# A decoder layer on one core: small matmuls moved to halves of TensorE's columns, with the order of all engines written anew

## The chip, the cores and the metric

The kernel runs on one core of a Trainium2 chip. The metric is the device time of one execution in microseconds (us). Runs of one kernel agree here within about 0.05%.

## The reference

128 sequences of 64 tokens of width 128 (`x`, and a context of the same shape), all in float32, go through three parts, each with a residual and a layer norm:

```python
# 1: linear attention with positive features (2 heads of 64, 128 features), then an MLP
qp = exp(z_q - max) / sqrt(M) + eps;  kp = exp(z_k - max) / sqrt(M) + eps   # z from x, Wq, Wk, omega
out_t = sum_{s<=t} (qp_t . kp_s) v_s / sum_{s<=t} (qp_t . kp_s)             # within a sequence
h = norm(x + out @ Wo);  x1 = norm(x + relu(h @ W1 + b1) @ W2 + b2)
# 2: retention over the context: turned queries and keys, a decay in place of a softmax
scores = (qh @ kh.T) * decay;  x2 = norm(x1 + scores @ (ctx @ Wv))
# 3: a recurrence over the 128 sequences, c of shape (64, 128)
f = sigmoid(x2_t @ wf + c @ uf + bf);  i = sigmoid(x2_t @ wi + c @ ui + bi)
g = tanh(x2_t @ wc + c @ uc + bc);     c = f * c + i * g
out = norm(x2 + tanh(x2 @ wo + c_final @ uo + bo))
```

## The kernel before, in words

The 8192 tokens are cut into 32 blocks of 256 tokens (two tiles of 128 tokens, four sequences). Every engine has its own program: a list of small steps, written out by hand for the first and last blocks and as a loop body, unrolled three times, for the blocks between. In one turn of the body TensorE works on six blocks at once: block `i` is projected, `i - 1` is in attention, `i - 2` in the MLP, `i - 3` in retention, `i - 4` and `i - 5` in the recurrence. Each step waits on semaphores of other engines and counts one up. Nothing reorders steps at run time, so a step that waits holds up all that stands behind it on its engine.

The steps that the change touches most, with the lines of the profile:

- `gate_matmul` (line 409): one product of the recurrence, a 128x128 weight with the 64 columns of `state`. A step of the recurrence (`step0_` to `step3_cand` and `_gates`, one per sequence of the block) has three of them. ScalarE then takes three tanh, VectorE three small operations (`cell_in`, `cell_keep`, `cell_state`, lines 2060 to 2270), and only then the next step can begin. The last step's state must be there before `gates_of_x_lo` of the next block.
- `attention_scores0` and `1` (552, 560): four 128x128 products a block; `mask_scores` on VectorE (2095) takes them from PSUM and puts zeros where a key is later or belongs to the tile's other sequence.
- `retained_values` (567): two products `ctx @ Wv`. `retention_scores` (719): two products; `decay_scores` (2281) multiplies them by the decay.
- `second_layer0` and `1` (667, 701): eight products of the MLP's second layer.

These operands are float32; the profile has two weight loads and two matmuls for each such product, called passes here. `three` (403 to 405) splits an operand in a high and a low part and runs three single passes, with 256 or 512 moving columns. `keep_warm` runs matmuls whose result nobody reads, at both ends of the program. PSUM has eight banks, given to the steps by hand (`Z`, `VQ`, `HID`, `ASC` and so on); a bank is used by several steps of a turn.

Of the kernel before, what the change touches and what calls it, by code (L numbers as in the profile page):

```python
# [12 lines left out]
P = 128  # L13
SEQS, SEQ, D = 128, 64, 128
TOKENS = SEQS * SEQ
T = 2
# [38 lines left out]
def program(nc, x_rows, x_cols, ctx_cols, weights, out_bias, consts, out):  # L55
# [19 lines left out]
    with ExitStack() as ctx:  # L75
# [38 lines left out]

        def turned(table):

            return c(table).unsqueeze(1).broadcast_to([P, STEPS, SEQ])
# [82 lines left out]
        def gate(g, k):  # L200
# [16 lines left out]
         cand2_mm, gates2_mm, cand3_mm, gates3_mm, omega0_mm, omega1_mm, value_w1_mm, beta_mm) = (  # L217
# [5 lines left out]
                             "value_w1_mm", "beta_mm"))  # L223
# [5 lines left out]
         tanh_f3_a, qk_hi_a, omega_hi0_a, omega_hi1_a, value_hi_a) = (  # L229
# [6 lines left out]
                             "value_hi_a"))  # L236
# [4 lines left out]
         qs_v, rw_v, s2_v, s2st_v, s2mv_v, x2_v, cell_keep0_v, state0_v,  # L241
         cell_in1_v, cell_keep1_v, state1_v, cell_in2_v, cell_keep2_v, state2_v, cell_in3_v, cell_keep3_v,
         state3_v, omega_lo1_v, value_lo_v, state_2, warm_v) = (
# [5 lines left out]
                             "cell_keep0_v", "state0_v", "cell_in1_v", "cell_keep1_v", "state1_v", "cell_in2_v",  # L249
                             "cell_keep2_v", "state2_v", "cell_in3_v", "cell_keep3_v", "state3_v", "omega_lo1_v",  # L250
                             "value_lo_v", "state_2", "warm_v"))

        (xlo_p, uve_p, urs_p, xb_p, s1ve_p, s1rs_p, x1lo_p, qT_p,
         clo_p, kc_p, ks_p, s2ve_p, s2rs_p, x2lo_p, x2all_p) = (
            sem(n) for n in ("xlo_p", "uve_p", "urs_p", "xb_p", "s1ve_p", "s1rs_p",
                             "x1lo_p", "qT_p", "clo_p", "kc_p", "ks_p", "s2ve_p",
                             "s2rs_p", "x2lo_p", "x2all_p"))
# [14 lines left out]
        def _(sp):  # L272
# [16 lines left out]

            def load_x_attn(b):  # L290
# [7 lines left out]
            def load_ctx(b):  # L298

                if live(b - 1):  # L300
                    sp.wait_ge(v_mm, b)
                if live(b - 1):
                    sp.wait_ge(clo_p, b)
                sp.dma_start(ctxT[:], ctx_cols[bass.ds(b, 1), :, :].rearrange("o p n -> (o p) n")).then_inc(ctx_in, 16)

# [6 lines left out]
            def load_xT(b):  # L312

                if live(b - 1):
                    sp.wait_ge(xlo_p, b)
                sp.dma_start(xT[:], x_cols[bass.ds(b, 1), :, :].rearrange("o p n -> (o p) n")).then_inc(xT_in, 16)

            def body(i):

                load_x_attn(i - 2)  # L320
                load_ctx(i - 3)
                load_x_mlp(i - 2)
                load_xT(i)
# [9 lines left out]
            load_x_mlp(0)  # L333
            load_xT(2)
            load_x_attn(1)
            load_ctx(0)
            load_x_mlp(1)
            load_xT(3)
            with sp.Fori(4, 25) as i:
                body(i)  # L340
            load_x_mlp(23)
            load_ctx(22)
            load_xT(25)
            load_x_attn(23)
            load_x_attn(24)
            load_xT(26)
            load_x_attn(25)
            load_ctx(23)
            load_x_mlp(24)
            load_ctx(24)  # L350
            load_x_mlp(25)
            load_xT(27)
            load_x_mlp(26)
            load_xT(28)
            load_x_attn(26)
            load_ctx(25)
            load_x_attn(27)
            load_xT(29)
            load_x_attn(28)
            load_x_mlp(27)  # L360
            load_ctx(26)
            load_ctx(27)
            load_x_attn(29)
            load_x_mlp(28)
            load_xT(30)
            load_x_mlp(29)
            load_xT(31)
            load_x_attn(30)
            load_ctx(28)
            load_x_mlp(30)  # L370
            load_ctx(29)
            load_ctx(30)
            load_x_attn(31)
            load_ctx(31)
            load_x_mlp(31)
# [16 lines left out]
        def _(pe):  # L392
# [66 lines left out]
            def beta_part():  # L459
# [4 lines left out]
                mm.then_inc(beta_mm, 1)  # L464
# [52 lines left out]
            def step1_cand(b):  # L517

                pe.wait_ge(state0_v, b + 1)
                gate_matmul(2, 1).then_inc(cand1_mm, 1)  # L520

            def step1_gates(b):

                gate_matmul(0, 1)
                gate_matmul(1, 1).then_inc(gates1_mm, 1)

            def turn_features1(b):

                pe.wait_ge(exp1k_a, b + 1)
                for j in range(4):  # L530
                    mm = pe.transpose(FEAT_T[1][:, j * P:(j + 1) * P], feat[:, 1, j * M:(j + 1) * M], ident)  # L531
                mm.then_inc(feat_T1, 1)

            def retention_output(b):

                pe.wait_ge(rv_a, b + 1)
# [2726 lines left out]
```

## Time and profile before

| | us |
|---|---|
| three runs | 557.41 to 557.71, median 557.58 |
| the profiled execution | 556.94 |
| its span, first to last instruction | 555.1 |
| TensorE (PE) busy | 534.9 (96%) |
| weight loads (PEld) busy | 500.0 (90%) |
| VectorE (DVE) busy | 462.7 (83%) |
| ScalarE (ACT) busy | 441.4 (80%) |
| GpSimd (POOL) busy | 323.5 (58%) |

Matmuls are pipelined, and a matmul counts as busy until its modelled end; so a busy PE row says that there was always a matmul in flight, and the distance from one start to the next says how fast they go. A weight load runs beside the matmul ahead of it. The page gives the granted clock as full up to its last slice.

### The profile page before, as it was taken

How to read it: one execution, taken by the hardware profiler on the slowest of the kernel's cores; microseconds unless marked ns; L12 is line 12 of the kernel's file. 1: busy time of each engine (PE TensorE's matmuls, PEld its weight loads, DVE VectorE, ACT ScalarE, POOL GpSimd, SP SyncE). 2: the span in 40 equal slices, each digit the busy share in tenths (PEclk: the TensorE clock that was granted, in tenths of full speed). 3: DMA queues.
4: the chain of work that ended last, by engine and by line, in shares of the span. 5: the costliest groups of instructions: out<-in, count | busy, mean ns of one | idle time of the engine just before them, and what ended most of it. 6: DMA issues, size and time to landing. Idle time of an engine off the chain costs nothing.

```text
span 555.1 us, 13895 instructions
## 1 busy us (share of the span) xinstructions
PE 534.9 (96%) x4126; PEld 500.0 (90%) x4126; DVE 462.7 (83%) x1851; ACT 441.4 (80%) x1392; POOL 323.5 (58%) x586
## 2 busy tenths in 40 slices
PE   8999999999999999999999999999999999999990
PEld 6788999999999999999999999999999999988880
DVE  3589888988888888888898888888888798863697
ACT  4587888888888888888888888888778887763497
POOL 1145666656666665566665666666546664772286
PEclk9999999999999999999999999999999999999996
DMA  5111111011111111111101110110100110100034
GB/s 189 48 39 48 31 40 36 19 35 38 38 38 38 38 38 38 38 31 36 36 16 32 38 38 28 47 38 28 48 26 24 31 58 1 28 13 2 11 127 166
DMA packets 21635, 23.48 MB, mean 42 GB/s; under 512 B 2401, under 2 KB 19426, under 8 KB 21474
## 3 DMA queue, kind: packets, MB, share of 16 engines
q1 hardware_dynamic: 21602, 23.08, 13.3%
q8 instruction: 15, 0.25, 0.2%
q14 instruction: 18, 0.15, 0.1%
HBM read 18.88 MB, written 4.19 MB: 42 GB/s over the span
## 4 chain that ended last, share of the span: by engine, by line
PE 84%; DVE 6%; ACT 3%; DMA 2%; issue 1%; POOL 1%; SPq 0%; POOLq 0%; DVEq 0%
PE gate_banks L409 13%; PE bank L403 8%; PE bank L404 7%; PE bank L405 7%; PE bank L701 5%; PE bank L667 5%; PE gate_banks L684 4%; PE bank L719 3%; PE banks L593 3%; PE banks L711 3%; PE banks L560 3%; PE bank L531 2%; PE bank L539 2%; PE banks L567 2%; PE banks L552 2%; PE banks L600 2%
## 5 line engine op out<-in xcount | busy, mean ns | idle before, releaser
L409 PE MATMUL gate_banks<-state,gate_u 128*128 128x64 f32 x768 | 101.3, 267 | 0.3 <-DVE state L2136 0.3
L409 PEld LDWEIGHTS gate_banks<-state,gate_u 128*128 128x128 f32 x768 | 96.7, 191 | 3.8 <-DVE state L2084 1.9
L1977 DVE TENSOR_SCALAR x<-bank,mv,rstd 128x128 f32<-128x128 f32 x128 | 44.1, 402 | 2.3 <-POOL rstd L2922 1.6
L2934 POOL TENSOR_TENSOR x_lo<-x1T,x_hi 128x256 fp32r<-128x256 f32 x32 | 23.6, 739 | 36.0 <-ACT x1T L1369 33.2
L403 PE MATMUL bank<-sw_hi,x_lo 128*128 128x512 f32 x96 | 41.6, 434 | 0.0
L2946 POOL TENSOR_TENSOR x_lo<-x2T_all,x_hi 128x256 fp32r<-128x256 f32 x32 | 23.6, 738 | 28.3 <-ACT x_hi L1399 24.1
L403 PE MATMUL bank<-n_hi,sw_lo 128*128 128x256 f32 x128 | 39.1, 305 | 0.0
L404 PE MATMUL bank<-sw_lo,x_hi 128*128 128x512 f32 x96 | 38.1, 397 | 0.0
L405 PE MATMUL bank<-sw_hi,x_hi 128*128 128x512 f32 x96 | 38.0, 396 | 0.0
L405 PE MATMUL bank<-n_hi,sw_hi 128*128 128x256 f32 x128 | 35.8, 280 | 0.0
L404 PE MATMUL bank<-n_lo,sw_hi 128*128 128x256 f32 x128 | 35.7, 279 | 0.0
L701 PE MATMUL bank<-wts,hidden 128*128 128x128 f32 x256 | 35.1, 280 | 0.0
L2985 POOL TENSOR_TENSOR x_mlp_b<-x_mlp,wts 128x256 f32<-128x256 f32 x32 | 20.4, 637 | 23.7 <-DVE bank L2276 23.7
L2973 POOL TENSOR_TENSOR qT<-q_c,q_s 128x256 f32<-128x256 f32 x32 | 23.3, 727 | 18.7 <-DVE q_s L2236 11.0
L667 PE MATMUL bank<-wts,hidden 128*128 128x128 f32 x256 | 33.7, 275 | 0.0
L1342 ACT ACTIVATE hidden<-bank,b_beta 128x256 f32<-128x256 f32 x64 | 26.9, 472 | 7.3 <-PE bank L405 7.2
L667 PEld LDWEIGHTS bank<-wts,hidden 128*128 128x128 f32 x256 | 31.7, 191 | 0.5
L1965 DVE BATCH_NORM_STATS2 st<-bank 128x6 f32<-128x128 f32 x128 | 31.2, 286 | 0.5
L2902 POOL TENSOR_TENSOR x_lo<-xT,x_hi 128x256 fp32r<-128x256 f32 x32 | 23.9, 747 | 13.0 <-ACT x_hi L1444 13.0
L701 PEld LDWEIGHTS bank<-wts,hidden 128*128 128x128 f32 x256 | 31.2, 192 | 0.1
L1457 ACT ACTIVATE cand<-gate_banks,gate_b 128x64 f32<-128x64 f32 x32 | 10.1, 317 | 24.3 <-PE gate_banks L409 24.3
L2236 DVE TENSOR_TENSOR q_s<-bank,con 64x256 f32<-64x256 f32 x64 | 27.0, 422 | 1.7 <-PE bank L405 0.3
(228 smaller groups left out, 1981.5 us busy)
## 6 DMA issues: line engine op xcount, KB each, us to landing
xT<-x_cols SPq DMA_DIRECT2D x32, 128.0 KB, 2.1
x_attn<-x_rows SPq DMA_DIRECT2D x32, 128.0 KB, 2.0
x_mlp<-x_rows SPq DMA_DIRECT2D x32, 128.0 KB, 2.1
ctxT<-ctx_cols SPq DMA_DIRECT2D x32, 128.0 KB, 2.1
out<-x_all SPq DMA_DIRECT2D x14, 256.0 KB, 2.0
wts<-weights SPq DMA_DIRECT2D x1, 1285.0 KB, 7.2
out<-x_all SPq DMA_DIRECT2D x4, 128.0 KB, 1.7
con<-consts SPq DMA_DIRECT2D x1, 320.0 KB, 4.5
```

The lines of the kernel that those rows point to most:

```text
L403: pe.matmul(dst, lhs_lo, rhs_hi, start=start, stop=False, skip_group_check=not start)
L404: pe.matmul(dst, lhs_hi, rhs_lo, start=False, stop=False, skip_group_check=not start)
L405: return pe.matmul(dst, lhs_hi, rhs_hi, start=False, stop=True, skip_group_check=not start)
L409: return pe.matmul(gate(g, k), gate_u[:, g, :], state[:], start=False, stop=True, skip_group_check=True)
L667: mm = pe.matmul(Y[:, t * P:(t + 1) * P], hidden[:, f, t * P:(t + 1) * P], w("w2")[:, f * P:(f + 1) * P], start=(f == 0 and t == 0), stop= ...
L701: mm = pe.matmul(Y[:, t * P:(t + 1) * P], hidden[:, f, t * P:(t + 1) * P], w("w2")[:, f * P:(f + 1) * P], start=(f == 0 and t == 0), stop= ...
L1342: ins = act.activation(hidden[:, f, :], HID[f // 2][:, (f % 2) * BT:(f % 2 + 1) * BT], ACT.Relu, bias=b1[:, f:f + 1])
L1965: ins = dve.bn_stats(st[n][:, t, :], src[t] if isinstance(src, list) else src[:, t, :])
L1977: ins = dve.tensor_scalar(dst[:, t, :], src[t] if isinstance(src, list) else src[:, t, :], mv[n][:, t, 0:1], rstd[n][:, t:t + 1], ALU.subt ...
L2236: ins = dve.tensor_tensor(q_s[to, :].rearrange(three_dims, s=STEPS), Q[of, 0:BT].rearrange(three_dims, s=STEPS), turned("q_sin")[of], ALU. ...
L2902: pool.tensor_tensor(x_lo[:], xT[:], x_hi[:].bitcast(F32), ALU.subtract).then_inc(xlo_p, 1)
L2934: pool.tensor_tensor(x1_lo[:], x1T[:], x1_hi[:].bitcast(F32), ALU.subtract).then_inc(x1lo_p, 1)
```

## The change

Products whose output has two sequences of 64 rows, or that can be cut so, are issued as two products on 64 columns of the array each, one that writes partitions 0 to 63 of PSUM and one that writes 64 to 127: the recurrence's gates, the attention scores, the retained values, the second layer, and the retention scores. For both kinds of scores the part between different sequences is no longer computed; a score bank holds 64 columns for a tile and head in place of 128, and VectorE reads these 64 columns twice, with a mask that has zeros in the other half, so that its operations keep their output of 512 and 256 elements. All other products stay on the whole array.

The loop body of every engine has a new order. On TensorE the halved steps stand in three groups of a turn: scores, retained values and step 2; step 3 alone; step 0, the second layer, the retention scores and step 1. The banks are given anew, the start and the end are written anew, and a few waits are added for the new order (`kT_p`, `b1_v`, `rk_hi_a`, `cell_in0_v`).

```diff
+        def both(of, n):
+            return of.rearrange("p (j n) -> p j n", j=n).unsqueeze(2).broadcast_to([P, n, 2, SEQ])
+        def masked(table, n):
+            return c(table).rearrange("p (s n) -> p s n", s=2).unsqueeze(1).broadcast_to([P, n, 2, SEQ])
...
-        Z, FEAT_T = [bank[4], bank[2]], [bank[5], bank[2]]
-        VQ = [bank[7], bank[5]]
-        NORM_T, HID, Y, X1_T = bank[6], [bank[2], bank[2]], bank[3], bank[3]
-        Q, K, V, RSC, ROUT, X2_T = bank[7], bank[7], bank[6], bank[7], bank[4], bank[3]
-        ASC, NUM = bank[5], [bank[5], bank[6]]
+        Z, FEAT_T = [bank[2], bank[4]], [bank[2], bank[6]]
+        VQ = [bank[7], bank[3]]
+        NORM_T, HID, Y, X1_T = bank[4], [bank[4], bank[2]], bank[5], bank[4]
+        Q, K, V, RSC, ROUT, X2_T = bank[5], bank[3], bank[6], bank[7], bank[7], bank[7]
+        ASC, NUM = bank[2], [bank[5], bank[6]]
...
             def gate_matmul(g, k):
-                return pe.matmul(gate(g, k), gate_u[:, g, :], state[:], start=False, stop=True, skip_group_check=True)
+                for half in HALVES:
+                    mm = pe.matmul(gate(g, k)[half, :], gate_u[:, g, half], state[:], start=False, stop=True,
+                                   skip_group_check=True)
+                return mm
...
             def attention_scores0(b):
                 pe.wait_ge(featT0_a, b + 1)
                 for h in range(HEADS):
-                    at = (0 * HEADS + h) * P
-                    mm = pe.matmul(ASC[:, at:at + P], featT[:, 0, (HEADS + h) * P:(HEADS + h + 1) * P],
-                                   featT[:, 0, h * P:(h + 1) * P], start=True, stop=True)
+                    at = (0 * HEADS + h) * SEQ
+                    for half in HALVES:
+                        mm = pe.matmul(ASC[half, at:at + SEQ], featT[:, 0, (HEADS + h) * P:(HEADS + h + 1) * P][:, half],
+                                       featT[:, 0, h * P:(h + 1) * P][:, half], start=True, stop=True)
...
-                    mm = pe.matmul(V[:, t * P:(t + 1) * P], ctxT[:, t * P:(t + 1) * P], w("rv"), start=True, stop=True)
+                    for half in HALVES:
+                        mm = pe.matmul(V[half, t * P:(t + 1) * P], ctxT[:, t * P:(t + 1) * P][:, half], w("rv"),
+                                       start=True, stop=True)
...
-                        mm = pe.matmul(Y[:, t * P:(t + 1) * P], hidden[:, f, t * P:(t + 1) * P], w("w2")[:, f * P:(f + 1) * P],
-                                       start=(f == 0 and t == 0), stop=(f == FC - 1), skip_group_check=True)
+                        for half in HALVES:
+                            mm = pe.matmul(Y[half, t * P:(t + 1) * P], hidden[:, f, t * P:(t + 1) * P][:, half],
+                                           w("w2")[:, f * P:(f + 1) * P], start=(f == 0 and t == 0), stop=(f == FC - 1),
+                                           skip_group_check=True)
...
-                    mm = pe.matmul(RSC[:, r], kT[:, r], qT[:, r], start=True, stop=True)
+                    for half in HALVES:
+                        mm = pe.matmul(RSC[half, t * SEQ:(t + 1) * SEQ], kT[:, r][:, half], qT[:, r][:, half],
+                                       start=True, stop=True)
...
             def body(i):
-                step1_cand(i - 5)
-                step1_gates(i - 5)
-                turn_features1(i - 1)
-                retention_output(i - 4)
-                keys(i - 3)
                 attention_scores0(i - 1)
                 attention_scores1(i - 1)
-                pe.wait_ge(nlo_v, i - 1)
                 retained_values(i - 3)
-                first_layer0(i - 2)
                 step2_cand(i - 5)
                 step2_gates(i - 5)
+                pe.wait_ge(k_a, i - 2)
+                project_vqk1(i)
+                pe.wait_ge(relu01_a, i - 1)
+                turn_x1(i - 3)
                 attend0(i - 1)
                 pe.wait_ge(rv_a, i - 2)
                 attend1(i - 1)
-                turn_x1(i - 3)
-                project_vqk0(i)
-                pe.wait_ge(relu01_a, i - 1)
-                first_layer1(i - 2)
-                pe.wait_ge(x2_v, i - 3)
-                project_z0(i)
-                pe.wait_ge(x1T_a, i - 2)
                 turn_x2(i - 4)
                 step3_cand(i - 5)
                 step3_gates(i - 5)
+                first_layer1(i - 2)
+                pe.wait_ge(x1T_a, i - 2)
+                project_z1(i)
+                pe.wait_ge(x2hi_a, i - 3)
+                project_vqk0(i)
                 pe.wait_ge(u10_v, i)
-                project_vqk1(i)
+                queries(i - 3)
+                gates_of_x_lo(i - 4)
                 pe.wait_ge(relu23_a, i - 1)
-                project_z1(i)
-                pe.wait_ge(bias0_v, i + 1)
-                queries(i - 3)
-                second_layer0(i - 2)
-                gates_of_x_lo(i - 4)
+                project_z0(i)
                 gates_of_x(i - 4)
                 step0_cand(i - 4)
                 step0_gates(i - 4)
+                pe.wait_ge(qc_v, i - 2)
+                second_layer0(i - 2)
                 second_layer1(i - 2)
-                pe.wait_ge(bias1_v, i + 1)
-                turn_features0(i)
+                pe.wait_ge(bias0_v, i + 1)
                 retention_scores(i - 3)
+                step1_cand(i - 4)
+                step1_gates(i - 4)
+                pe.wait_ge(exp1k_a, i + 1)
                 turn_u(i - 1)
+                turn_features1(i)
+                turn_features0(i)
+                retention_output(i - 3)
+                keys(i - 2)
+                first_layer0(i - 1)
...
-                dve.tensor_tensor(ret_w[:], RSC[:, 0:BT].rearrange("p (t n) -> p t n", t=T),
-                                  c("decay").unsqueeze(1).broadcast_to([P, T, P]), ALU.mult).then_inc(rw_v, 1)
+                dve.tensor_tensor(ret_w[:].rearrange("p t (s n) -> p t s n", s=2),
+                                  both(RSC[:, 0:T * SEQ], T), masked("decay", T), ALU.mult).then_inc(rw_v, 1)
...
-                dve.tensor_tensor(attn_w[:].rearrange("p t (h n) -> p (t h) n", h=HEADS),
-                                  ASC[:].rearrange("p (j n) -> p j n", j=T * HEADS),
-                                  c("causal").unsqueeze(1).broadcast_to([P, T * HEADS, P]), ALU.mult).then_inc(aw_v, 1)
+                dve.tensor_tensor(attn_w[:].rearrange("p t (h s n) -> p (t h) s n", h=HEADS, s=2),
+                                  both(ASC[:, 0:T * HEADS * SEQ], T * HEADS), masked("causal", T * HEADS), ALU.mult).then_inc(aw_v, 1)
```

## Rows read from the trace of the kernel before

**Rows 1.** The page: the span, and busy time, share and instructions of each engine.
```profile
span 555.1 us, 13895 instructions
PE 534.9 (96%) x4126; PEld 500.0 (90%) x4126; DVE 462.7 (83%) x1851; ACT 441.4 (80%) x1392; POOL 323.5 (58%) x586
```

**Rows 2.** Busy time in stretches: PE, PEld, DVE, ACT, POOL; clock, DMA share, GB/s.
```profile
25.00:498.00 473.00, 470.34 (x3745) 447.44 (x3744) 411.03 (x1608) 390.61 (x1255) 290.10 (x503) 1.00 0.12 34
...
200.00:300.00 100.00, 100.00 (x803) 95.99 (x802) 88.62 (x346) 84.55 (x274) 62.26 (x108) 1.00 0.12 37
...
498.00:521.00 23.00, 22.76 (x137) 17.88 (x136) 9.21 (x38) 8.71 (x30) 3.97 (x8) 1.00 0.01 1
```

**Rows 3.** Groups of PE by shape: count, busy us and mean ns, idle before.
```profile
L409 PE MATMUL gate_banks<-state,gate_u 128*128 128x64 f32 x768 | 101.3, 267 | 0.3 <-DVE state L2136 0.3
...
L667 PE MATMUL bank<-wts,hidden 128*128 128x128 f32 x256 | 33.7, 275 | 0.0
...
L552 PE MATMUL banks<-featT 128*128 128x128 f32 x128 | 19.6, 276 | 0.0
```

**Rows 4.** Timeline of weight loads, one turn: start, duration, line, operation, count.
```profile
200.13 0.75 PEld L409 LDWEIGHTS gate_banks<-state,gate_u 128*128 128x128 f32 x6
200.80 0.53 PEld L593 LDWEIGHTS banks<-values,attn_w 128*128 128x128 f32 x4
...
206.65 0.98 PEld L667 LDWEIGHTS bank<-wts,hidden 128*128 128x128 f32 x8
207.55 0.42 PEld L676 LDWEIGHTS gate_banks<-x_hi,sw_lo 128*128 128x128 f32 x3
...
215.15 0.75 PEld L409 LDWEIGHTS gate_banks<-state,gate_u 128*128 128x128 f32 x6
```

**Rows 5.** Timeline of PE near 521 us, float32 passes of 512 columns.
```profile
520.59 1.02 PE L510 MATMUL banks<-out_u,state 128*128 128x512 f32 x2
521.44 0.27 PE L515 MATMUL bank<-out_u,state 128*128 128x128 f32 x1
```

**Rows 6.** Timeline of PE at 516 us, around a product on one array row.
```profile
515.85 0.50 PE L421 MATMUL bank<-wts,x2T_all 128*128 128x128 f32 x3
516.28 0.69 PE L470 MATMUL bank<-bo_row,ones_row 1*128 1x256 f32 x2
516.91 0.73 PE L399 MATMUL bank<-warm 128*128 128x512 f32 x2
```

**Rows 7.** The same stretch, weight loads.
```profile
516.28 0.29 PEld L470 LDWEIGHTS bank<-bo_row,ones_row 1*128 1x128 f32 x2
516.90 0.30 PEld L399 LDWEIGHTS bank<-warm 128*128 128x128 f32 x2 [0.33 <-issue]
```

**Rows 8.** Timeline of PE near 4 us, products on 64 array rows each.
```profile
3.83 0.42 PE L437 MATMUL bank<-wts 64*128 64x128 f32 x1
3.84 0.42 PE L444 MATMUL bank<-wts 64*128 64x128 f32 x1
4.04 0.42 PE L438 MATMUL bank<-wts 64*128 64x128 f32 x1
```

**Rows 9.** The same stretch, weight loads.
```profile
3.83 0.33 PEld L438 LDWEIGHTS bank<-wts 64*128 64x128 f32 x1
3.85 0.33 PEld L445 LDWEIGHTS bank<-wts 64*128 64x128 f32 x1
```

**Rows 10.** Timeline of all engines, from step 0 of the recurrence to step 1.
```profile
208.59 0.75 PEld L409 LDWEIGHTS gate_banks<-state,gate_u 128*128 128x128 f32 x6
...
210.43 0.22 DVE L2270 SCALAR_TENSOR_TENSOR state<-gate_banks,gain 128x64 f32<-128x64 f32 x1
...
211.26 0.75 PEld L409 LDWEIGHTS gate_banks<-state,gate_u 128*128 128x128 f32 x6
```

**Rows 11.** Waits of DVE: for whom, total us, times, longest.
```profile
DVE ret_w L2281 <- PE bank L719: 10.6, 25, 1.6
DVE den L2114 <- PE banks L600: 10.5, 26, 0.7
```

More of the change, by code:

```diff
@@ L515, in state_sum @@
                 pe.matmul(bank[2][:, 0:D], state2[:].rearrange("p a b -> p (a b)"), out_u[:], start=False, stop=True).then_inc(f_add_mm, 1)
[L517 to L536, printed above, removed]
-                pe.wait_ge(rw_v, b + 1)
-                for t in range(T):
-                    mm = pe.matmul(ROUT[:, t * P:(t + 1) * P], ret_w[:, t, :], rv[:, t, :], start=True, stop=True)
-                mm.then_inc(rout_mm, 1)
-            def keys(b):
-                pe.wait_ge(clo_p, b + 1)
-                three(K[:, 0:BT], s("rk", sw_lo), s("rk", sw_hi), ctx_lo[:], ctx_hi[:]).then_inc(k_mm, 1)
             def attention_scores0(b):
@@ L587, in step2_gates, with project_vqk1, turn_x1 @@
                 gate_matmul(1, 2).then_inc(gates2_mm, 1)
+            def project_vqk1(b):
+                if first(b):
+                    pe.wait_ge(value_lo_v, 1)
+                pe.wait_ge(xlo_p, b + 1)
+                r = slice(1 * P, 2 * P)
+                three(VQ[1][:], x_lo[:, r], x_hi[:, r], s("front", sw_lo)[:, 512:1024], s("front", sw_hi)[:, 512:1024]).then_inc(vqk1_mm, 1)
+            def turn_x1(b):
+                pe.wait_ge(x1_v, b + 1)
+                turn(X1_T, x1).then_inc(x1_T, 1)
             def attend0(b):
@@ L2132, in cell_state2 @@
-            def cell_state2(b):
-                dve.wait_ge(cell_in2_v, b + 1)
-                dve.wait_ge(cell_keep2_v, b + 1)
-                dve.scalar_tensor_tensor(state[:], gate(0, 2), 0.5, gain[:], ALU.mult, ALU.add).then_inc(state2_v, 1)
-            def first_head1(b):
-                dve.wait_ge(rden_v, b + 1)
-                dve.wait_ge(xa_in, nth(b, 16, 16))
-                dve.scalar_tensor_tensor(u[:, 1, :], NUM[1][:, 0:D], rden[:, 1, 0:1], x_attn[:, 1, :], ALU.mult, ALU.add).then_inc(u01_v, 1)
@@ new lines, in s2_stats, with cell_keep1, s2_moments @@
+            def s2_stats(b):
+                dve.wait_ge(s2_v, b + 1)
+                row_stats(2, S2).then_inc(s2st_v, 1)
+            def cell_keep1(b):
+                dve.wait_ge(tanh_f1_a, b + 1)
+                dve.scalar_tensor_tensor(gate(0, 1), gate(0, 1), 1.0, state[:], ALU.add, ALU.mult).then_inc(cell_keep1_v, 1)
+            def s2_moments(b):
+                if isinstance(b, int):
+                    dve.wait_ge(s2st_v, b + 1)
+                mean_var(2).then_inc(s2mv_v, 1)
@@ new lines, in normalise_s2, with cell_in2, cell_keep2 @@
+            def normalise_s2(b):
+                dve.wait_ge(s2rs_p, b + 1)
+                normalise(2, x2, S2).then_inc(x2_v, 1)
+            def cell_in2(b):
+                dve.wait_ge(tanh_c2_a, b + 1)
+                dve.wait_ge(tanh_i2_a, b + 1)
+                dve.scalar_tensor_tensor(gain[:], IN_GATE, 1.0, cand[:], ALU.add, ALU.mult).then_inc(cell_in2_v, 1)
+            def cell_keep2(b):
+                dve.wait_ge(tanh_f2_a, b + 1)
+                dve.scalar_tensor_tensor(gate(0, 2), gate(0, 2), 1.0, state[:], ALU.add, ALU.mult).then_inc(cell_keep2_v, 1)
@@ new lines, in cell_state2, with denominators, inverse_den @@
+            def cell_state2(b):
+                dve.wait_ge(cell_in2_v, b + 1)
+                dve.wait_ge(cell_keep2_v, b + 1)
+                dve.scalar_tensor_tensor(state[:], gate(0, 2), 0.5, gain[:], ALU.mult, ALU.add).then_inc(state2_v, 1)
+            def denominators(b):
+                dve.wait_ge(num1_mm, b + 1)
+                dve.tensor_scalar(den[:], SUMS, FEAT_EPS, None, ALU.add).then_inc(den_v, 1)
+            def inverse_den(b):
+                dve.wait_ge(den_v, b + 1)
+                dve.reciprocal(rden[:], den[:]).then_inc(rden_v, 1)
@@ L2497, in _ @@
             decay_scores(2)
+            cell_in1(1)
+            n_low(4)
+            cell_keep1(1)
+            cell_state1(1)
+            s1_moments(3)
+            add_retained(2)
+            s2_stats(2)
+            s2_moments(2)
+            normalise_s1(3)
+            mask_scores(5)
+            normalise_s2(2)
+            cell_keep2(1)
+            cell_in2(1)
+            cell_state2(1)
+            denominators(5)
+            inverse_den(5)
+            first_head1(5)
             with dve.Fori(6, 25, 3) as i:
@@ L2989, in body @@
                 x_low(i)
+                keep_x2(i - 5)
+                ctx_low(i - 3)
                 variance_s1(i - 3)
```

2121 lines of the change are left out of this document (1045 added, 1076 removed).

## The prediction

> **What bounds the kernel now.** I read the page first: TensorE 96% busy, its weight loads 90%, VectorE 83% [rows 1]. The stretches then say where: from 200 to 300 us matmuls are in flight all of the time, loads for 96 us of 100, VectorE works 88.6 and ScalarE 84.6 us [rows 2]. The groups by shape show what the matmuls wait for: almost nothing (0.3 us of idle time ahead of 768 gate passes), while a pass with only 64 moving columns counts as long as one with 128, 267 against 275 ns [rows 3]. So not the streaming but something else sets the pace, and the timeline of loads shows it: six gate passes take 200.80 - 200.13 = 0.67 us, eight passes of the second layer 207.55 - 206.65 = 0.90 us, 112 ns each in both [rows 4]. A turn takes 215.15 - 200.13 = 15.02 us [rows 4], with no gap. The bound is the distance of passes, 112 ns, and with 64 columns the load is what fills it: a float32 pass of 512 columns starts (521.44 - 520.59)/2 = 0.43 us ahead of the next [rows 5], so 128 columns stream in 107 ns and 64 in 54.
>
> **What the change touches.** Per block: 12 gate products (24 passes), 4 attention scores (8), 2 retention scores (4), 2 retained values (4), 8 of the second layer (16): 56 passes, 6.3 of the 15.02 us; the counts are the program's, two passes a product, and 768/32, 256/32 for each half of the layer and 128/32 agree [rows 3]. Each becomes a pair of half passes.
>
> **A pair of half passes.** Before, no product uses half of the columns. Nearest are four products on half of the rows near 4 us, two on rows 0 to 63 and two on 64 to 127. Their passes start in pairs 0.01 us apart, though lines 444 and 445 stand behind 437 and 438 in the program, and the pairs follow at 0.21 us; their loads start in pairs too [rows 8, 9]. So two half arrays can load and multiply at once (at half the later pace: 0.21 for 128 columns against 0.107).
>
> If halves of the columns do the same, a half load is 64 columns long, half of what paces a pass, 56 ns, beside 54 ns of streaming; both halves at once, a pair costs 56 where a pass cost 112. That holds for the 36 passes with 64 moving columns (gates and both scores): 36 x 56 = 2.02 us. The other 20 (retained values, second layer) keep 128 columns: 107 ns of streaming against 112, at most 0.1 us; I take 0.05. The bound on the other side: the halves take turns in loading. Then a pair costs two half loads, 112 ns, and the 56 passes give nothing. I take the first end, because the row halves, the nearest row, show loads side by side.
>
> The Trainium skill states for tiles of either kind that they operate independently and can run weight load and matmul in parallel ("TensorEngine Tiling (Array Packing)", Tiling Modes): by it the sum below stands; by the other bound the time is rival 1's.
>
> **The change of mode.** Around a product that uses one row of the array the profile shows what going to another tiling costs. The last full pass starts at about 516.08 (three from 515.85, 0.11 apart) [rows 6]; the next load only at 516.28 and its first matmul one load later, 0.11 (two loads span 0.29, one lasts 0.18), at 516.39 [rows 7]; in a row of full passes it would have started at 516.19. That is 0.20 us. On the way back two passes of 256 columns, 0.215 each (half of the 0.43 above), end streaming at 516.82; the load comes at 516.90, its matmul at 517.01: 0.19 us [rows 7]. The body has three groups of halves, six changes. Going in, the first load is a half: 0.20 - 0.06 = 0.14; coming out 0.20: 3 x 0.34 = 1.02 us a block. Bounds: nothing (if columns do not drain) to 6 x 0.20 = 1.2 us.
>
> The Trainium skill speaks against the change in the same section: changing the tiling mode drains TensorE. The trace agrees for rows of the array, at 0.2 us each; by the rule the bound of nothing falls away for columns too, and the sum stays.
>
> **The block.** 15.02 - 2.02 - 0.05 + 1.02 = 13.97 us on TensorE. What hid under 15.02 us now has 13.97: VectorE's work is 88.62 x 15.02/100 = 13.3 us a block, ScalarE's 12.7 [rows 2]. The masks keep 512 and 256 elements, so I let both stand. VectorE would be at 95%. Its idle time, 1.7 us a block, is mostly waiting for TensorE's results (10.6 us in all for retention scores, 10.5 for the sums of attention [rows 11]), so it can shrink, but steps in a fixed order will not fit without gaps. Bounds: no new stall, or VectorE keeps its 1.7 us and the block stays at 15.0. I take 0.2, near the lower end, because the recurrence still fits: from the start of step 0's loads to its state are 210.65 - 208.59 = 2.06 us, and step 1 begins 0.61 us later [rows 10], so the room behind step 0's last load (0.67 us) is 2.0 us. In the new order that room holds 16 pairs of the second layer (1.75) and 4 of the scores (0.22), again 2.0; between steps 1 and 2 stands more, and between 2 and 3 four turns and eight passes of attention (12 x 0.112 = 1.34), two changes (0.34) and a projection of three passes on 512 columns, each above 0.112: over 2.0 too. 13.97 + 0.2 = 14.17, so 0.85 us less a block. Added waits (`kT_p` and the like) are for results that the same order already needs; I give them nothing beyond the 0.2. A late one would hold step 1 behind it, and with it the next turn's step 2.
>
> GpSimd keeps its 16 operations in a new order at 62% [rows 2]. The moved loads of SP are covered: DMA is busy 12% [rows 2], and a late `xT` or `ctxT` would first show as ScalarE waiting, and `x_attn`, now asked for one block further on, has only `x_mlp` queued behind it on SP; nothing to 1 us in all.
>
> **How long this holds.** From 25 to 498 us TensorE is busy 470 of 473 us [rows 2], that is 473/15.02 = 31.5 blocks' worth: 31.5 x 0.85 = 26.8 us.
>
> From 498 to 521 us the last steps of the recurrence run one after the other, VectorE busy only 9 of 23 us [rows 2]. There each of some eight steps has six passes on the chain (0.67), three pairs of two passes after (0.34); going in drains while the state is awaited, coming out lies behind the step. Between nothing and 8 x 0.33 = 2.7 us; I take 1, since matmuls that fill the gaps also move. Before 25 us the order changes under waits of other engines: nothing, give or take 1. The output behind 521 us is not touched.
>
> **The sum.** Against the profiled execution's 556.94 us (span 555.1, 1.8 around it): 556.94 - 26.8 - 1 = 529.1. The median of the runs shown is 0.6 above that execution: 530 us.
>
> **Rivals.**
> 1. *Loads of the halves take turns.* For it: all full passes here are spaced by loads, and in no row do two loads share the same array rows and run at once. Against it: the row halves. The pairs then save nothing and the changes cost 1.02 us: (16.04 - 15.02) x 31.5 = 32, so 589 us. It decides from a pair costing (36 x 112 - 1020)/36 = 84 ns on: above that the change loses. The Trainium skill has this rule: a load overlaps matmuls in flight only where the row group differs ("TensorE: Matmul & The Clock Gate", Part 3, The mechanism), and column halves share all rows. Against it stand loads here that start while a matmul on the same rows is in flight (every full pass).
> 2. *The matmuls take turns as well*, the halves do nothing that the change is for. Then 64 columns cost as before, but 20 passes with 128 cost 214 for 112: 2.0 us more a block, 589 + 31.5 x 2.0 = 652 us. Only if rows and columns behave quite differently.
> 3. *VectorE and the order take the gain.* Loads run at once, but TensorE waits at the ends of groups, above all for `attend0` (behind the mask) and step 3. With 0.5 to 1.05 us of stalls a block in place of 0.2 the time is 540 to 557. For it: 95% of VectorE in a fixed order. Against it: what it waits for is TensorE, which gets faster.
>
> **Chances.** Forecast, 516 to 540 us: 0.66. Rival 3, 540 to 558: 0.13. Rival 1, 575 to 600: 0.16. Rival 2, near 650: 0.05. A measurement here tells 0.2% (1.1 us) from no change; of rival 3 nearly all lies beyond it on the fast side, 0.10, with 0.02 on no change and 0.01 slower. Faster 0.76, same 0.02, slower 0.22. The lower end: changes at half price and no stall give 13.46 us a block, where VectorE's 13.3 leaves no room for any wait; I take 13.75 as reachable, 557.6 - 40 - 1 = 516. The range is 516 to 562, which holds the first two cases.
>
> **What would show it.** After the change: loads of 64 columns, in pairs about 0.01 us apart, pairs of gate passes 56 ns apart; 107 to 112 ns for pairs of the second layer; 0.25 us from the last half pass to the next full one; a turn of 14.0 to 14.4 us; VectorE above 92% between 200 and 300 us; matmul gaps a few tenths a block. Half loads that follow one another at 56 ns would show rival 1, pairs of the second layer at 214 ns rival 2, and a turn above 14.6 us with waits for `attn_w` or `state` rival 3. The forecast fails if halves of columns do not load at once, if a change costs well beyond 0.2 us, or if VectorE's operations on columns read twice become longer.

## The result and the profile after

The changed kernel took 532.57 us (median of 4 runs, 532.36 to 532.67) against 557.55 (557.41 to 557.71): a ratio of 0.955, 95% interval 0.9535 to 0.9568. The forecast was 530 us, its range 516 to 562. The profiled execution took 532.65 us, 24.3 less than the one of before.

The page of the changed kernel, and a stretch of its loop (PE, PEld, DVE, ACT, POOL; clock, DMA share, GB/s), against [rows 1, 2]:

```profile
span 530.8 us, 17586 instructions
...
PE 507.3 (96%) x5912; PEld 449.1 (85%) x5912; DVE 452.3 (85%) x1851; ACT 434.2 (82%) x1392; POOL 323.3 (61%) x586
```
```profile
200.00:300.00 100.00, 99.28 (x1234) 90.08 (x1231) 89.84 (x363) 86.70 (x286) 64.20 (x112) 1.00 0.12 37
```

TensorE still sets the pace, with more instructions in less time; in 100 us its matmuls now have 0.7 us of gaps where there were none. The chained end became shorter too: its last eight steps of the recurrence, from the first step's matmuls to the first product with the final state, took 519.62 - 499.87 = 19.75 us before and take 495.60 - 477.10 = 18.50 us after. First the kernel before, then the changed one:

```profile
499.87 0.78 PE L409 MATMUL gate_banks<-state,gate_u 128*128 128x64 f32 x6
...
519.62 0.70 PE L500 MATMUL bank<-out_u,state 128*128 128x256 f32 x2
```
```profile
477.10 0.57 PE L416 MATMUL gate_banks<-state,gate_u 128*64 128x64 f32 x12
...
495.60 0.70 PE L508 MATMUL bank<-out_u,state 128*128 128x256 f32 x2
```

The loads of one turn, around the first and the third group of halves, against [rows 4]:

```profile
203.74 0.19 PEld L411 LDWEIGHTS bank<-n_hi,sw_hi 128*128 128x128 f32 x1
204.06 0.31 PEld L531 LDWEIGHTS bank<-featT 128*64 128x64 f32 x8
204.29 0.32 PEld L540 LDWEIGHTS bank<-featT 128*64 128x64 f32 x8
204.52 0.42 PEld L548 LDWEIGHTS banks<-wts,ctxT 128*64 128x64 f32 x8
204.91 0.48 PEld L416 LDWEIGHTS gate_banks<-state,gate_u 128*64 128x64 f32 x12
205.46 0.19 PEld L409 LDWEIGHTS bank<-sw_hi,x_lo 128*128 128x128 f32 x1
...
212.61 0.43 PEld L416 LDWEIGHTS gate_banks<-state,gate_u 128*64 128x64 f32 x12
213.37 0.85 PEld L667 LDWEIGHTS banks<-wts,hidden 128*64 128x64 f32 x16 [0.33 <-DVE q_c L2149]
214.18 0.91 PEld L677 LDWEIGHTS banks<-wts,hidden 128*64 128x64 f32 x16
215.06 0.37 PEld L689 LDWEIGHTS bank<-qT,kT 128*64 128x64 f32 x8
```

The eight half loads of `attention_scores0`, four pairs, start within 204.29 - 204.06 = 0.23 us: 58 ns a pair. One by one in the trace, the two loads of a pair start 7 ns apart and each lasts 137 ns. Eight pairs with 128 columns take 215.06 - 214.18 = 0.88 us, 110 ns each, as whole passes did (112). The third group is interrupted: in this turn the second layer waits 0.33 us for `q_c`, which VectorE writes.

The groups by shape, against [rows 3]: a half pass of the gates is in flight for 226 ns, where a whole one took 267, and one of the second layer for 275 as before; but now two are in flight side by side.

```profile
L416 PE MATMUL gate_banks<-state,gate_u 128*64 128x64 f32 x1536 | 70.6, 226 | 0.6 <-DVE state L2288 0.6
...
L667 PE MATMUL banks<-wts,hidden 128*64 128x128 f32 x512 | 34.0, 275 | 1.4 <-DVE q_c L2149 1.1 <-DVE q_s L2131 0.2
```

The turns themselves, by the first load of `attention_scores0` (line 531):

```profile
175.73 0.31 PEld L531 LDWEIGHTS bank<-featT 128*64 128x64 f32 x8
...
189.90 0.31 PEld L531 LDWEIGHTS bank<-featT 128*64 128x64 f32 x8
...
204.06 0.31 PEld L531 LDWEIGHTS bank<-featT 128*64 128x64 f32 x8
...
218.71 0.31 PEld L531 LDWEIGHTS bank<-featT 128*64 128x64 f32 x8
...
232.87 0.31 PEld L531 LDWEIGHTS bank<-featT 128*64 128x64 f32 x8
```

They take 14.17, 14.16, 14.65, 14.16 us: every third is 0.49 longer, all through the loop (mean 14.32), where before every turn took 15.02. The waits of TensorE and of VectorE (us in total, times, longest) name `q_c` for it, six times, and show that VectorE's wait for the retention scores, 10.6 us in [rows 11], has shrunk to 2.4, while that for attention's sums has grown from 10.5 to 15.1:

```profile
PE banks L667 <- DVE q_c L2149: 1.1, 6, 0.2
...
DVE den L2293 <- PE banks L586: 15.1, 29, 1.4
...
DVE ret_w L2205 <- PE bank L689: 2.4, 3, 1.6
```

And VectorE in that long turn shows where it begins:

```profile
207.59 0.16 DVE L2293 TENSOR_SCALAR den<-banks 128x4 f32<-128x4 f32 x1 [0.45 <-PE banks L586]
207.78 0.18 DVE L2298 RECIPROCAL rden<-den 128x4 f32<-128x4 f32 x1
208.10 0.35 DVE L2304 SCALAR_TENSOR_TENSOR u<-banks,rden,x_attn 128x128 f32<-128x128 f32 x1
208.74 0.35 DVE L2071 SCALAR_TENSOR_TENSOR u<-banks,rden,x_attn 128x128 f32<-128x128 f32 x1 [0.28 <-issue]
...
212.90 0.41 DVE L2149 TENSOR_TENSOR q_c<-banks,con 128x256 f32<-128x256 f32 x1
```

Between lines 2304 and 2071 lies the end of VectorE's loop body (a branch back, every three blocks): 0.64 us from start to start where the turns between have 0.27. `q_c` ends at 213.31, and the second layer's loads begin at 213.37, because `Q` and `Y` now share a bank. Load by load against the turn before, 0.41 of the 0.49 us is lost there, and 0.09 at `turn_u`, which now stands behind a wait for ScalarE's exponentials.

### The profile page after: what moved, and what is told of

Its sections match the earlier page's. It is cut to its first block, busy times and chain, and to the rows that moved or that the text cites. A ratio compares the mean times of both kernels' runs of the same rounds, so it can differ in the third digit from the quotient of the medians.

```text
span 530.8 us, 17586 instructions
## 1 busy us (share of the span) xinstructions
PE 507.3 (96%) x5912; PEld 449.1 (85%) x5912; DVE 452.3 (85%) x1851; ACT 434.2 (82%) x1392; POOL 323.3 (61%) x586
## 4 chain that ended last, share of the span: by engine, by line
PE 69%; DVE 14%; ACT 8%; issue 4%; DMA 2%; POOL 2%; SPq 1%; DVEq 0%; POOLq 0%; ACTq 0%
PE bank L409 8%; PE gate_banks L416 7%; PE bank L411 6%; PE bank L410 6%; PE banks L667 5%; PE banks L677 4%; PE bank L423 4%; PE gate_banks L650 3%; PE banks L579 3%; PE banks L586 3%; PE bank L729 2%; ACT x_all L1952 2%; PE banks L714 2%; PE bank L721 2%; PE banks L548 2%
## 5 line engine op out<-in xcount | busy, mean ns | idle before, releaser
L416 PE MATMUL gate_banks<-state,gate_u 128*64 128x64 f32 x1536 | 70.6, 226 | 0.6 <-DVE state L2288 0.6
L416 PEld LDWEIGHTS gate_banks<-state,gate_u 128*64 128x64 f32 x1536 | 57.1, 137 | 13.3 <-issue 5.1
L409 PE MATMUL bank<-sw_hi,x_lo 128*128 128x512 f32 x128 | 55.0, 430 | 0.2
L667 PE MATMUL banks<-wts,hidden 128*64 128x128 f32 x512 | 34.0, 275 | 1.4 <-DVE q_c L2149 1.1
L677 PE MATMUL banks<-wts,hidden 128*64 128x128 f32 x512 | 33.4, 273 | 0.0
L1984 DVE BATCH_NORM_STATS2 st<-banks 128x6 f32<-128x128 f32 x128 | 31.1, 284 | 0.3
L667 PEld LDWEIGHTS banks<-wts,hidden 128*64 128x64 f32 x512 | 27.4, 137 | 3.1 <-DVE q_c L2149 2.2
L1504 ACT ACTIVATE x_hi<-xT 128x256 fp32r<-128x256 f32 x32 | 13.4, 418 | 20.2 <-PE bank L411 18.7
L411 PEld LDWEIGHTS bank<-sw_hi,x_hi 128*128 128x128 f32 x128 | 24.3, 190 | 5.9
L677 PEld LDWEIGHTS banks<-wts,hidden 128*64 128x64 f32 x512 | 28.9, 137 | 0.1
L2131 DVE TENSOR_TENSOR q_s<-banks,con 64x256 f32<-64x256 f32 x64 | 27.0, 422 | 2.3 <-PE banks L411 0.7
L409 PEld LDWEIGHTS bank<-sw_hi,x_lo 128*128 128x128 f32 x128 | 24.3, 190 | 4.6 <-ACT hidden L1478 0.6
```

What stands on the lines that cost most here:

```text
L409: pe.matmul(dst, lhs_lo, rhs_hi, start=start, stop=False, skip_group_check=not start)
L411: return pe.matmul(dst, lhs_hi, rhs_hi, start=False, stop=True, skip_group_check=not start)
L416: mm = pe.matmul(gate(g, k)[half, :], gate_u[:, g, half], state[:], start=False, stop=True, skip_group_check=True)
L667: mm = pe.matmul(Y[half, t * P:(t + 1) * P], hidden[:, f, t * P:(t + 1) * P][:, half], w("w2")[:, f * P:(f + 1) * P], start=(f == 0 and t ...
L677: mm = pe.matmul(Y[half, t * P:(t + 1) * P], hidden[:, f, t * P:(t + 1) * P][:, half], w("w2")[:, f * P:(f + 1) * P], start=(f == 0 and t ...
L1984: ins = dve.bn_stats(st[n][:, t, :], src[t] if isinstance(src, list) else src[:, t, :])
```

## The experiments

The theory: halves of 64 columns run side by side and give 2.0 us a block, a group costs 0.34 us for its two changes, the order gives nothing by itself, and VectorE's loop end makes the long turn. Rivals: the new order gives the gain; halves with 128 columns give part of it; VectorE, being full, makes the long turn. "Turn" below is the distance from one `attention_scores0` to the next; the first figure is that of two turns in three. In these experiments the runs of the kernel before spread by 1.3 to 7 us on one chip (0.2 to 1.3%, not 0.05%), so differences of one or two us are read from the turns of the traces and not from the medians.

**All products whole, in the new order.**

```diff
-                for half in HALVES:
-                    mm = pe.matmul(gate(g, k)[half, :], gate_u[:, g, half], state[:], ...)
+                return pe.matmul(gate(g, k), gate_u[:, g, :], state[:], ...)
...   # the same at the scores, retained values and second layer; the masks as before
```

> The kernel after with all five kinds of products on the whole array again (and the two masks as before); order, banks, waits, start and end stay new. Theory (the halves bring the gain, the order by itself nothing): TensorE is back to 109 passes of 109 to 117 ns and 12 of 234 a block, 15.0 to 15.1 us, and no change of mode: 555 to 560 us. Rival (the new order removes waits of its own): clearly below 550 us.

Measured: 559.31 us, ratio 1.0031 (1.0013 to 1.0048); turn 15.07, every third 15.37. The order alone gives nothing. The third turn is long here too, with VectorE less busy than before [rows 2]:

```profile
200.00:300.00 100.00, 99.82 (x795) 95.44 (x794) 86.29 (x341) 84.70 (x271) 60.98 (x105) 1.00 0.12 37
```

This speaks against a full VectorE as its cause; the runs without a loop, below, decide it.

**All halves, in the old order**, where they stand in seven groups a turn.

```diff
-                return pe.matmul(gate(g, k), gate_u[:, g, :], state[:], ...)
+                for half in HALVES:
+                    mm = pe.matmul(gate(g, k)[half, :], gate_u[:, g, half], state[:], ...)
...   # the same at both kinds of scores, retained values and second layer, with the new masks
```

> The kernel before with the same five kinds of products on halves and with the new masks; the order of before stays. In that order the halved steps stand in seven groups a block. Theory (a pair with 64 columns saves 54 ns, 36 a block; one with 128 columns 3 ns, 20 a block; each group costs 0.35 us for two changes of mode): 15.02 - 1.94 - 0.05 + 7 x 0.35 = 15.5 us a block, 565 to 580 us, slower than before. Rival (changes of mode are hidden or cost nothing): below 13.7 us a block and some 515 us.

Measured: 569.24 us, ratio 1.0211 (1.0172 to 1.0249); turn 15.40, with none longer. The halves alone make the kernel slower: seven groups cost (15.40 - 15.02 + 1.98)/7 = 0.34 us each, the 1.98 being 36 pairs at 58 for 112 ns and 20 at 110. The loads show a group's price: behind the last pair of the 128-column products the next whole load starts only at 203.64, with a gap.

```profile
203.04 0.42 PEld L581 LDWEIGHTS banks<-wts,ctxT 128*64 128x64 f32 x8
203.64 0.19 PEld L411 LDWEIGHTS bank<-n_hi,sw_lo 128*128 128x128 f32 x1 [0.17 <-issue]
```

**Gates whole, the rest as changed.** The edit of the first experiment, at `gate_matmul` alone.

> The kernel after with the recurrence's 12 gate products a block on the whole array; scores, values, second layer and retention scores stay on halves. Theory: 24 passes of 112 in place of 24 pairs of 58 ns, +1.29 us a block, and two groups in place of three, -0.35: +0.94 us a block on the 14.33 measured, less the 0.16 us of stall that slack can take back; 555 to 563 us, about the time of before. Rival (the gates' pairs give little because the recurrence is a chain of waits): 532 to 540 us.

Measured: 557.14 us, ratio 0.9988 (0.9963 to 1.0014); turn 14.99, third 15.19. The time lies in the range expected. Without the gates' 24 pairs a turn is 0.82 us longer, 0.12 less than the sum of 0.94 (some of it was to be taken back from stalls), and nothing is left of the gain.

**Second layer whole**, which splits the third group of the turn in two.

```diff
-                        for half in HALVES:
-                            mm = pe.matmul(Y[half, t * P:(t + 1) * P], hidden[:, f, t * P:(t + 1) * P][:, half], ...)
+                        mm = pe.matmul(Y[:, t * P:(t + 1) * P], hidden[:, f, t * P:(t + 1) * P], ...)
```

> The kernel after with the second layer's eight products a block on the whole array, in their place between step 0 and the retention scores; so the third group is cut in two. Theory: halves with 128 moving columns gain only some 3 ns a pass (0.05 us a block), and one group more costs 0.35 us: +0.4 us a block, 541 to 547 us. Rival A (halves with 128 columns gain in themselves, say 20 ns a pass): 550 us and more. Rival B (a change of mode is hidden behind the wait for VectorE there): 532 to 535 us.

Measured: 540.69 us, ratio 0.9689 (0.9647 to 0.9731); turn 14.52, third 14.78. The time is 0.3 us below the range expected. The short turns grew by 0.355 us; less 0.03 for 16 passes at 112 in place of 110 ns, this is 0.32, about one group's price. Halves with 128 columns save next to nothing themselves, but fill the room between step 0 and step 1 without a change of mode. The long turns grew by only 0.13, which takes the time to the low side.

**Retained values whole, behind step 2**, so that the count of groups stays.

```diff
+                    mm = pe.matmul(V[:, t * P:(t + 1) * P], ctxT[:, t * P:(t + 1) * P], w("rv"), start=True, stop=True)
...
-                retained_values(i - 3)
                 step2_cand(i - 5)
                 step2_gates(i - 5)
+                retained_values(i - 3)
```

> The kernel after with the two retained values products a block on the whole array and put behind step 2, so that the first group has one filler less and the number of groups stays three. Theory (halves with 128 moving columns gain about 3 ns a pass): 4 passes cost 0.01 us a block more, nothing else: 531.5 to 534 us. Rival (halves with 128 columns save real time, or step 2, now 0.44 us earlier, waits for its state): above 537 us.

Measured: 537.5 us, ratio 0.9639 (0.9626 to 0.9653); turn 14.36, third 14.87, 0.2 more than the change has. The theory's range missed, and the second half of the rival holds: step 2 now stands right behind the scores and waits for step 1's state, which VectorE ends at 191.85. Step 2's loads, due some 0.06 us behind the last pair of the scores at 191.65, begin at 191.90, and that is the 0.2:

```profile
191.47 0.32 PEld L540 LDWEIGHTS bank<-featT 128*64 128x64 f32 x8
191.53 0.40 PE L540 MATMUL bank<-featT 128*64 128x64 f32 x8
191.62 0.23 DVE L2253 SCALAR_TENSOR_TENSOR state<-gate_banks,gain 128x64 f32<-128x64 f32 x1
...
191.90 0.43 PEld L416 LDWEIGHTS gate_banks<-state,gate_u 128*64 128x64 f32 x12
```

**VectorE's loop seven blocks long in place of three.**

```diff
-            with dve.Fori(6, 25, 3) as i:
-                for n in range(3):
+            with dve.Fori(6, 25, 7) as i:
+                for n in range(7):
```

> The kernel after with VectorE's loop unrolled seven times in place of three (three turns for the same 21 blocks, so three loop ends in place of seven); nothing else changes, the order of all steps is the same. Theory: the 0.49 us that one block in three is longer (14.66 against 14.17) come from VectorE's own loop end, about 0.37 us without work, which TensorE meets at the wait ahead of the second layer: four ends less, 4 x 0.49 = 2.0 us, 530.6 us, and the long blocks come every seventh. Rival A (the loop ends of TensorE or another engine): one block in three stays long, 532.5 us. Rival B (VectorE is simply full and catches up there): the time stays, the stall moves.

Measured: 537.5 us, ratio 0.963 (0.9613 to 0.9647), 5 us slower than the change. The time expected (530.6) missed. The long third turn is gone (14.17, with one of about 14.39 in each seven), so the end of the loop of three blocks did make it. But at both of this loop's jumps back VectorE stands for 2.7 to 2.8 us:

```profile
178.95 0.35 DVE L2304 SCALAR_TENSOR_TENSOR u<-banks,rden,x_attn 128x128 f32<-128x128 f32 x1
182.11 0.35 DVE L2071 SCALAR_TENSOR_TENSOR u<-banks,rden,x_attn 128x128 f32<-128x128 f32 x1 [2.80 <-issue]
```

Nothing in the trace is waited for there, and those two turns take 18.05 and 17.23 us.

**`query_cos` two steps earlier on VectorE**, ahead of the second bias.

```diff
+                query_cos(i - 3)
                 ...   # u_moments and the bias for the features
-                query_cos(i - 3)
```

> The kernel after with VectorE's query_cos put ahead of u_moments and z_bias_of1 (two steps earlier, about 0.5 us); the second layer's bank is then free earlier. Theory (the late query_cos is what holds the second layer, and the bias behind it has 0.4 us of slack): the long block in three shrinks by most of its 0.49 us, up to 3.4 us in all: 529 to 531 us. Rival (what is put back, z_bias_of1, is as late as query_cos was): 532 us and more, with ScalarE's exponentials and the turns of the features late in its place.

Measured: 532.44 us, ratio 0.955 (0.9537 to 0.9563), no change; the long turn is 14.58. The rival holds: `q_c` is no longer waited for, but ScalarE now waits for the bias that was put behind it. So the bank shared by `Q` and `Y` is the way by which VectorE's pause arrives in the changed kernel, and not the only one. Its waits for that bias (us in total, times, longest) in the changed kernel, and then in this one:

```profile
ACT feat L1510 <- DVE z_bias L2144: 7.8, 13, 2.0
```
```profile
ACT feat L1510 <- DVE z_bias L2144: 13.4, 27, 2.0
```

**VectorE's middle blocks without a loop.**

```diff
-            with dve.Fori(6, 25, 3) as i:
-                for n in range(3):
-                    body(i + n)
+            for i in range(6, 27):
+                body(i)
```

> The changed kernel with VectorE's 21 middle blocks written out one after the other, without a loop; nothing else differs. Theory (the long third block comes from the end of VectorE's loop body, 0.37 us, which reaches TensorE through q_c): there are no seven loop ends left, each third block falls from 14.66 to 14.17 us, 7 x 0.49 = 3.4 us less, 529.2 us (528.5 to 530.5). Rival (VectorE's instructions are fetched as they are used, and straight code of this length stalls as the ends of the loop of seven blocks did, 2.7 us each): at least two such gaps without the 0.22 us ends, 535 us or more. Third: a long block remains every third time without a loop end, so something else makes it, 532.5.

**The loop's boundary moved**, VectorE's order kept.

```diff
             def body(i):
+                denominators(i - 1)
+                inverse_den(i - 1)
+                first_head1(i - 1)
                 ...
-                denominators(i)
-                inverse_den(i)
-                first_head1(i)
```

> The changed kernel with VectorE's instructions in exactly the same order, and only the place of the loop's boundary moved: the denominators, their reciprocal and the first product by it of a block, the last three steps of the body, are now the first three of the next body (for the block before), so that the loop turns just ahead of VectorE's wait for the denominators' matmul, which is 0.5 us a block on the mean in the changed kernel. Theory (the 0.37 us of a loop end reach TensorE through q_c): the end now lies in a wait that VectorE has anyway, each third block falls from 14.66 to 14.2 or 14.3 us, 529.5 us (528.7 to 530.8). Rival (the pause delays whatever comes behind it, since VectorE has nothing to spare in that block): the third block stays at 14.5 or more, 532 to 533 us.

Measured on one chip: without a loop 529.79 us, ratio 0.9484 (0.9437 to 0.953); with the boundary moved 530.92, ratio 0.9503 (0.9458 to 0.9548). Without a loop the time is in the range expected, the step from line 2304 to 2071 takes 0.27 us, and the turns 14.11, each third one too:

```profile
206.91 0.35 DVE L2304 SCALAR_TENSOR_TENSOR u<-banks,rden,x_attn 128x128 f32<-128x128 f32 x1
207.18 0.34 DVE L2071 SCALAR_TENSOR_TENSOR u<-banks,rden,x_attn 128x128 f32<-128x128 f32 x1
```
```profile
174.75 0.31 PEld L531 LDWEIGHTS bank<-featT 128*64 128x64 f32 x8
...
188.86 0.31 PEld L531 LDWEIGHTS bank<-featT 128*64 128x64 f32 x8
...
202.97 0.31 PEld L531 LDWEIGHTS bank<-featT 128*64 128x64 f32 x8
...
217.09 0.31 PEld L531 LDWEIGHTS bank<-featT 128*64 128x64 f32 x8
```

With the boundary moved the third turn falls from 14.66 to 14.32 and the others stay at 14.17: most of the pause lies in a wait that VectorE has anyway, 0.15 us still comes through. Its median is 0.1 us above the range expected. To set the version without a loop beside the changed kernel, both ran once more on one chip:

> The changed kernel once more, unaltered, on one chip with the next, so that the two can be set side by side: a ratio to before of 0.955.

> The changed kernel with VectorE's middle blocks written out without a loop, beside the changed kernel on one chip. Theory (its loop ends cost 3.4 us): 3.0 to 3.5 us below the run of the changed kernel, a ratio to before of 0.949. Rival (the difference between the two was one of chips): less than 1 us between them.

Measured: 533.45 us, ratio 0.954 (0.9506 to 0.9574), and 529.26 us, ratio 0.9459 (0.9425 to 0.9492). The intervals don't touch: the version without a loop beats both kernels. Its median is 4.2 us below that of the changed kernel, more than the 3.0 to 3.5 expected. By the traces its loop turns (scores of block 6 to those of block 25) are 272.2 - 268.7 = 3.5 us shorter: six long turns of 14.66 and thirteen of 14.17 became 14.11, less 0.5 for two turns that are longer here. The two profiled executions are 4.5 us apart; another 0.7 us of that stands already ahead of the first block's scores, where the two programs do the same, and is not the loop's.

## Why the prediction was right, and where it was not

**Loads and matmuls of halves side by side:** held. Pairs of 64 columns take 58 ns, forecast 56, which is 36 x 2 = 0.07 us a block; pairs of 128 take 110. So rival 1, which loses from 84 ns a pair on, and rival 2, with 214 ns for 128 columns, fall. The two loads of a pair lie on the same array rows, start 7 ns apart, and overlap the matmuls of the pair before. The Trainium skill has the rule that a load overlaps matmuls in flight only where the row group differs ("TensorE: Matmul & The Clock Gate", Part 3, The mechanism); the measurement speaks against it.

**The changes of mode:** held. Around the first group the matmuls are:

```profile
203.85 0.28 PE L411 MATMUL bank<-n_hi,sw_hi 128*128 128x256 f32 x1
...
205.46 0.50 PE L409 MATMUL bank<-sw_hi,x_lo 128*128 128x512 f32 x1
205.80 0.40 PE L410 MATMUL bank<-sw_lo,x_hi 128*128 128x512 f32 x1
206.03 0.40 PE L411 MATMUL bank<-sw_hi,x_hi 128*128 128x512 f32 x1
```

A row of whole passes with 256 columns starts every 117 ns here, a row of half pairs every 58. Going in, the second half pair starts 315 ns behind the last whole pass (at 203.85), so 140 beyond 117 + 58. Coming out, the second whole pass (at 205.80) starts 494 ns behind the last pair; a pass with 512 columns takes 231 ns, so the first counts from 263, 205 beyond 58. That is 0.345 us for this group against the 0.34 worked out from a one-row product [rows 6, 7], and experiments two and four give 0.34 and 0.32 a group by the turns. The Trainium skill states a drain for a change of tiling mode ("TensorEngine Tiling (Array Packing)", Tiling Modes); these measurements agree.

**The block:** forecast 13.97 on TensorE and 0.2 of stalls, 14.17; measured 14.17 in two turns of three and 14.65 in the third. The mis-sized term is TensorE's own: with VectorE's loop gone the turn is 14.11, 0.14 over the forecast; 0.07 is the pairs, 0.02 the changes (3 x 0.345 for 1.02, taking the first group's price for all three), and 0.05 is not assigned. The other 0.05 of the short turns and the 0.49 of the long ones went with the loop. So the stall is 0.21 a turn (14.32 - 14.11), as sized, but this is luck: the prediction put it on VectorE filled to 95% in a fixed order, and it is a pause of VectorE's loop, most of which arrives through a bank shared by `Q` and `Y`. That two turns in three take the 14.17 forecast is luck as well, as 14.11 of it is TensorE's.

**VectorE above 92%:** wrong. It is at 89.8, that is 0.898 x 14.32 = 12.9 us a turn for the 13.3 taken. Its operations did not get shorter (the mask of attention 683 ns for 667, that of retention 414 for 424, all durations together 559 for 562 us); they follow each other more closely, and overlapped time counts once in a busy share. The step that failed is to carry busy time per block over to another order: by the same stretch of 100 us it is 13.2 us a turn with halves in the old order, and 13.1 with whole products in the new one. Rival 3 therefore had less for it than thought: VectorE had 1.4 us of room a turn, and still passed its pause on. The largest single part of that room, 15.1 us in 29 waits, is its wait for attention's sums, which ends ahead of the loop end; with the loop's boundary moved ahead of that wait, most of the pause was gone.

**How long it holds:** the forecast, 0.85 us less a block from 25 us on and 1 us for the chained end, against what came, the 24.3 us split by the same points in both traces:

| stretch | forecast, us less | measured, us less |
|---|---|---|
| start, to the scores of block 6 (at 93 us before) | 3.9 | 3.2 |
| 19 turns, to the scores of block 25 (at 378 us before) | 16.2 | 13.3 |
| to the chained end | 6.8 | 6.3 |
| the chained end, its last eight steps | 1 | 1.25 |
| the output behind it | 0 | 0.25 |

So the miss lies in the loop turns, and the chained end, whose place between nothing and 2.7 us was only assumed, came out near the 1 us taken.

**The sum:** 529.1 was forecast for the profiled execution, 532.65 measured, 3.5 more: 2.9 in the loop turns, 0.6 at the start, 0.5 behind the loop, less 0.25 each in the chained end and the output.

## What to carry to other kernels

Column halves pay where the load and not the streaming sets the distance of passes, here 54 ns for each pair of 64 columns; a group has to win back 0.35 us, some seven such pairs, so the order must gather them, and products that gain nothing are worth halving if they close a gap between two groups. A stall that comes every n-th turn is to be looked for at an engine's loop end before it is put down to that engine's load: undo the loop and see. Busy time per block does not carry over from one order to another when operations overlap.

## What was not expected of the hardware

The end of VectorE's loop of three blocks puts two operations 0.37 us further apart, each time; with a body of seven blocks both jumps back took 2.7 to 2.8 us, while the same blocks written straight, a longer program, ran with no loop turn above 14.41. The page shows the instruction traffic of the changed kernel, of the loop of seven, and of no loop (packets, MB, share); these programs differ in VectorE's part alone:

```profile
q14 instruction: 19, 0.16, 0.1%
```
```profile
q14 instruction: 33, 0.27, 0.2%
```
```profile
q14 instruction: 29, 0.24, 0.1%
```

The traces also show when it comes. With the loop of seven one such packet moves within each of the two stops. This is the DMA view of the first, from 179.31 to 182.11 us:

```profile
q14 instruction: 1, 0.01, 0.7%
```

In the records of VectorE's sequencer, 2.78 us pass there from the end of the branch at the loop's end to the first instruction behind the jump; in the loop of three 0.26. Between 112 and 390 us the loop of three moves no packet on this queue at all, and the straight program 11, without a stop of this kind. So the pause of the loop of three, which stays, is the jump itself without a fetch; in the loop of seven a fetch of instructions falls into each stop, while straight code is fetched as it runs without stopping like this. That the stop is the wait for this fetch fits these traces, though no run changed the fetch alone.

Two of the 19 turns without a loop took 14.3 to 14.4 us, the same two in both of its profiled executions. In each, VectorE pauses ahead of the lost time without a wait that the trace shows, at an operation that follows at once in the other turns:

```profile
241.34 0.23 DVE L2173 SCALAR_TENSOR_TENSOR gain<-gate_banks,cand 128x64 f32<-128x64 f32 x1 [0.27 <-issue]
```

The other pause, of 0.28 us, ends at 267.04, 25.7 us later, and an instruction packet starts 0.7 to 0.8 us behind each; but other packets come without a longer turn, so the cause stays open. The 0.05 us that the short turns lose to a loop stand at a few places, 0.02 to 0.03 of them at `turn_u`; why they do is open too.
